# A four-batch transformer block with a selective scan: the front of the next batch moves into the second half of the running scan

## The chip, the cores and the metric

The kernel runs on one core of one Trainium2 chip. A core has engines that each work off their own list of instructions and wait for one another by semaphores: PE (TensorE, matmuls, with PEld for its weight loads), DVE (VectorE), ACT (ScalarE), POOL (GpSimd) and SP (SyncE, which here only issues DMA transfers). They share the on-chip memory SBUF; PE writes its results to the small memory PSUM. The metric is the device time of one execution in microseconds (us), as the median of three runs.

## The reference

Input is `x`, 4 batches of 512 tokens by 512 features, with two side inputs per batch, `fside` (512 x 512) and `ctx` (512 x 256). Four residual steps follow one another:

```python
x = x + _L0_xattn_ref(_layernorm(x), fside, ctx)     # int8 expert: quantize both sides, matmul, silu * up, quantize, matmul
x = x + _L0_ffn_ref(_layernorm(x), ...)              # gelu(h @ w1 + b1) @ w2 + b2, times the sigmoid of a router score
x = x + _L1_xattn_ref(ctx, _layernorm(x), ...)       # selective scan over ctx, gated by silu(layernorm(x))
x = x + _L1_ffn_ref(_layernorm(x), ...)              # softmax mixture of 8 low-rank maps
```

The third step is the one around which the kernel is built:

```python
x = einsum('ed,bld->bel', in_proj_w, ctx); u = silu(causal_conv4(x) + conv_b)
x_dbl = einsum('ke,bel->bkl', x_proj_w, u)           # rows: dt_lo (16), B (16), C (16)
delta = softplus(einsum('er,brl->bel', dt_proj_w, dt_lo) + dt_proj_b)
state_t = state_(t-1) * exp(delta_t * A) + (delta_t * u_t) * B_t
y_t = sum over the 16 states of state_t * C_t;  y = (y + D * u) * silu(z)
```

Nothing in it up to `y + D * u` depends on `x`: only the last product takes `z`, the layer norm of `x` after the first two steps. So the scan of a batch can run beside the first two steps of the same batch.

## The kernel before

**The scan.** For each batch the scan is cut into 64 steps: 16 states times 4 tiles of 128 channels (step i is state i // 4, tile i % 4). One step is a chain over four engines, each instruction over 128 channels and all 512 positions: POOL multiplies `du` (delta times u) by a row of B (`dbu`, L439), ACT makes the decay exp(delta * A) in PSUM (`decay`, L591), DVE runs the recurrence (L1153) and multiplies by a row of C (`cmul`, L1147), and POOL adds the result into `y` (`add_up`, L464). POOL forms the product three steps ahead of the sum (AHEAD = 3) in a ring of 8 buffers (RING = 8). The rows of B and C are spread over the 128 partitions by a matmul of PE with a 0/1 matrix: a row of C stays in PSUM (`bcC`, L805), a row of B goes through a PSUM bank (`bcB`, `cast_b`, L791) and is copied to one of two SBUF rows by ACT (`Bs`, `evac_b`, L586).

**The front of a scan.** Before the first step of a batch come: the transposed context (`ctx_t`), the input projection on PE with the convolution on DVE (`in_proj`, L1104: three multiply-adds for each of four tiles), the silu that makes `u` (`conv`), the x projection (`x_proj`) with DVE's split of the B and C rows in three bf16 parts (L1119 to L1124), the dt projection and the softplus (`dt_proj`, `soft`: ACT's relu and abs L560 and L561, exponential L566, 1 + e L568, DVE L1140, logarithm L570, then three POOL operations for each of four tiles, L446, L448, L450). The softplus is written as max(v,0) + log1p(exp(-|v|)).

**Buffers.** `delta`, `u`, `du` and `y` exist once. So the front of batch b waits for the scan of batch b-1 to be done with them, as in ACT's `in_proj` and POOL's softplus:

```python
after(act, "exp", b, 0)                    # all decays of the batches before b
def soft(b, when, piece):                  # POOL: twelve operations in one piece
    after(pool, "soft_v", b, 1)
    after(pool, "dt_proj_a", b, 2 * T + 3)
```

`after(eng, what, b, k)` makes an engine wait until `what` has been counted k times within batch b, so k = 0 means that all batches before b are done. `w1` of the first feed-forward layer lies in SBUF as two f16 halves (`w1_hl`), as high and low part.

**The order.** Five lists, one for each engine (`ORDER`), name the stages of one round in the order in which the engine's instructions are written. `walk` writes first the stages of batch 0 that are not late, then one round for each of the batches 1 to 3, in which stages that are late work for the batch before, and last the late stages of batch 3. Late before are the second half of the feed-forward layer (`up1`, `gelu1`, `dn1`, `route1`), the gate, the last layer, and the scan from step 53. Within an engine nothing overtakes: an instruction that waits holds up all that stand behind it. PE's results lie in four PSUM banks in two rings of two (`main`, `BANKS`).

So a steady round reads: scan steps 0 to 18 beside the quantized expert (`quant1`, `gateup`, `quant2`, `down`) and the last layer of the batch before; steps 19 to 63 beside the feed-forward layer (`up0`, `gelu0`, `dn0` for the first 256 tokens, `up1`, `gelu1`, `dn1` for the rest); then the gate of the finished scan (`gate_z`, `y_gate`, `y_add`), the front of the next one, and its layer norm and column maxima (`ln_q`, `cmax1`, `smooth1`).

## Time and profile before

| what | value |
|---|---|
| median of three runs | 1158.04 us (1157.3 to 1158.42) |
| profiled execution, own time | 1157.38 us |
| its span in the trace | 1155.6 us |
| mean granted TensorE clock, share of full speed | 0.858 |
| busy: PE, DVE, POOL, ACT | 75%, 73%, 66%, 57% of the span |
| DMA moved | 40.29 MB, mean 35 GB/s |

The profile follows one execution. Its 40 equal slices show the four batches as a pattern that comes back every nine slices (`POOL 0258669998285479997285479997275479997100`, the busy share in tenths): POOL is nearly full in three or four slices of each batch, drops to 2, and comes back. The first scan step of the third batch starts at 607.9 us of the trace and that of the fourth at 867.1; one steady batch is therefore 259.2 us. DVE's instructions at 816 to 867 us, between the last step of one scan and the first of the next, belong to the front, the gate, and the column maxima.

### The profile page before, as it was taken

What the parts mean: (1) busy time and instruction counts of PE and PEld (TensorE: products, weight loads), DVE (VectorE), ACT (ScalarE), POOL (GpSimd) and SP (SyncE); (2) the same over time, 40 slices, a digit from 0 to 9 for tenths busy, and PEclk for the clock granted to TensorE, in tenths of its full rate; (3) what the DMA queues carried; (4) which work ended last, traced back from release to release, by engine and by line L of the source; (5) the groups of instructions that cost most, each with busy time, mean ns of one, the idle gap of its engine ahead of it and who ended that gap; (6) DMA issues with size and microseconds to landing.
All of it is one profiled execution on the core that took longest, in us unless ns stands there. A gap on an engine that the chain in (4) does not pass through costs nothing. (4 is left out here: it accounts for less than half of the span.)

```text
span 1155.6 us, 12085 instructions
## 1 busy us (share of the span) xinstructions
PE 864.5 (75%) x3980; PEld 502.5 (43%) x3980; DVE 844.3 (73%) x1061; ACT 661.0 (57%) x946; POOL 762.4 (66%) x675
## 2 busy tenths in 40 slices
PE   5531437988876878988867878988867878989497
PEld 2220226555344436455334436454334447455243
DVE  4679897786678797776678897776688897774311
ACT  2629347858636357858636257858736258766120
POOL 0258669998285479997285479997275479997100
PEclk9755657999787898999877898999878998999779
DMA  8302110000000006000100006000100013000000
GB/s 225 144 2 81 65 55 1 1 1 1 4 34 1 1 2 236 1 1 1 36 2 0 1 5 233 1 1 1 37 1 0 1 54 130 1 1 1 0 1 36
DMA packets 25639, 40.29 MB, mean 35 GB/s; under 512 B 7061, under 2 KB 9657, under 8 KB 25066
## 3 DMA queue, kind: packets, MB, share of 16 engines
q1 hardware_dynamic: 25578, 39.54, 10.0%
q8 instruction: 31, 0.51, 0.2%
q14 instruction: 30, 0.25, 0.1%
HBM read 35.34 MB, written 4.19 MB: 34 GB/s over the span
## 5 line engine op out<-in xcount | busy, mean ns | idle before, releaser
L464 POOL TENSOR_TENSOR y<-y,ring 128x512 f32<-128x512 f32 x256 | 330.0, 1290 | 101.5 <-DVE ring L1147 101.4
L1153 DVE TENSOR_TENSOR_SCAN ring<-dA,ring 128x512 f32<-128x512 f32 x256 | 311.4, 1217 | 68.0 <-ACT dA L591 55.9
L439 POOL TENSOR_TENSOR ring<-du,Bs 128x512 f32<-128x512 f32 x256 | 331.8, 1298 | 3.6 <-ACT Bs L586 3.6
L591 ACT ACTIVATE dA<-delta,A_c 128x512 f32<-128x512 f32 x256 | 172.5, 686 | 143.9 <-DVE ring L1153 143.3
L939 PE MATMUL main<-late,fq 128*128 128x512 f32 x512 | 229.1, 604 | 0.0
L755 PE MATMUL main<-hb,w_hl 128*128 128x256 f16 x1536 | 187.2, 284 | 30.6 <-ACT fq L687 24.9
L1147 DVE TENSOR_TENSOR ring<-ring,bcC 128x512 f32<-128x512 f32 x256 | 169.6, 664 | 43.7 <-PE bcC L805 43.7
L755 PEld LDWEIGHTS main<-hb,w_hl 128*128 128x128 f16 x1536 | 154.5, 102 | 63.2 <-ACT fq L687 28.9
L939 PEld LDWEIGHTS main<-late,fq 128*128 128x128 f32 x512 | 99.6, 195 | 116.6 <-issue 114.4
L687 ACT ACTIVATE fq<-main,vecs,down_by 128x256 f32<-128x256 f32 x128 | 63.1, 562 | 5.9 <-PE main L755 5.3
L591 ACT ACT_TABLE_LOAD x44 | 56.5, 1283 | 17.2 <-DVE up_by L1061 16.4
L703 PE MATMUL main<-ident,xn 128*128 128x128 f32 x128 | 28.6, 397 | 45.9 <-DVE xn L1236 33.7
L805 PE MATMUL bcC<-bc,pick 96*128 96x512 bf16 x64 | 27.2, 426 | 47.7 <-DVE ring L1147 47.7
L987 PE MATMUL main<-UT,late 128*128 128x512 f32 x128 | 57.1, 594 | 1.0 <-ACT late L659 1.0
L755 PE MATMUL main<-V_hl,late 128*128 128x512 f16 x192 | 51.7, 428 | 3.7 <-DVE late L1325 2.8
L687 ACT ACT_TABLE_LOAD x40 | 51.3, 1283 | 5.1 <-PE main L755 4.4
L755 PE MATMUL main<-late,W_hl 128*128 128x512 f16 x192 | 49.4, 421 | 5.8 <-DVE late L1075 5.8
L1104 DVE SCALAR_TENSOR_TENSOR delta<-main,conv_c,delta 128x511 f32<-128x511 f32 (+2 forms) x48 | 35.4, 748 | 20.1 <-ACT delta L539 19.0
L586 ACT ACTIVATE Bs<-bcB 128x512 f32<-128x512 f32 x64 | 37.4, 584 | 21.2 <-PE bcB L791 18.4
L507 ACT ACTIVATE hb<-x,nmr_z,rs_z 128x512 f32<-128x512 f32 x16 | 12.1, 805 | 62.7 <-POOL nmr_z L422 62.7
L703 PE MATMUL main<-ident,late 128*128 128x128 f32 x128 | 24.6, 346 | 31.1 <-ACT late L516 25.4
L771 PE MATMUL main<-Bs,in_T 128*128 128x512 f32 x64 | 37.9, 745 | 11.5 <-DVE delta L1104 9.4
(221 smaller groups left out, 1244.1 us busy)
## 6 DMA issues: line engine op xcount, KB each, us to landing
late<-in_L_ffn_w_dram SPq DMA_DIRECT2D x5, 4096.0 KB, 13.5
x<-in_x_dram SPq DMA_DIRECT2D x4, 1024.0 KB, 7.1
fq<-in_fside_BxS2xS_dram SPq DMA_DIRECT2D x4, 1024.0 KB, 5.6
out_dram<-x SPq DMA_DIRECT2D x4, 1024.0 KB, 4.7
c_sb<-in_ctx_dram SPq DMA_DIRECT2D x4, 512.0 KB, 5.7
late<-in_L_ffn_V_dram SPq DMA_DIRECT2D x1, 1024.0 KB, 12.0
late<-in_L_ffn_U_dram SPq DMA_DIRECT2D x8, 128.0 KB, 5.5
y<-in_L_ffn_W_dram SPq DMA_DIRECT2D x1, 1024.0 KB, 5.9
```

What stands on the lines that cost most here:

```text
L439: nc.gpsimd.tensor_tensor(ring[:, i % RING, :], du[:, e, :], Bs[:, n % 2, :], ALU.mult).then_inc(sems["dbu"], 1)
L464: nc.gpsimd.tensor_tensor(y[:, e, :], y[:, e, :], ring[:, i % RING, :], ALU.add).then_inc(sems["ysum"], 1)
L586: nc.scalar.activation(Bs[:, n % 2, :], bcB[:], ACT.Copy).then_inc(sems["evB"], 1)
L591: nc.scalar.activation(dA[:, i % 2, :], delta[:, e, :], ACT.Exp, scale=A_c[:, e, n:n + 1]).then_inc(sems["exp"], 1)
L687: nc.scalar.activation(gT[:, f, :], src, ACT.Gelu_apprx_tanh, bias=b1_c[:, f:f + 1], scale=down_by[:, 0:1]).then_inc(sems[f"up{h}_a"], 1)
L703: return nc.tensor.transpose(dst, src, ident[0:src.shape[0], 0:src.shape[0]])
L755: m = nc.tensor.matmul(bank, left(a, k), right(c, k), start=(k == 0 and n == 0), stop=(k == DK - 1 and n == 2))
L771: m = nc.tensor.matmul(bank, in_T[:, k, e * P:(e + 1) * P], ctxT[:, k, :], start=(k == 0), stop=(k == CK - 1))
L939: m = nc.tensor.matmul(bank, gT[:, f, i * P:(i + 1) * P], w2_sb[:, f, :], start=False, stop=(f == FK - 1))
L987: m = nc.tensor.matmul(bank, vxT[:, i, j * P:(j + 1) * P], UT[:, j, :], start=(j == 0), stop=(j == T - 1))
L1147: nc.vector.tensor_tensor(r, r, bcC[:], ALU.mult).then_inc(sems["cmul"], 1)
L1153: nc.vector.tensor_tensor_scan(r, dA[:, i % 2, :], r, 0.0, ALU.mult, ALU.add).then_inc(sems["scan"], 1)
```

## The change

- `delta`, `du` and `y` exist twice, chosen by b % 2; `u` is gone (the silu is written into `y`, which D scales in place later). The temporaries of the front (`ctxT`, `xdbl`, `rest`, `mid`, and the softplus's `soft_w`) lie in `xn`, the buffer of the normalized tokens; the softplus's exponential lies in the new `du`. The three-part split of the B and C rows (`bc3`) exists twice. The column maxima go to `wsc_bc`, one after the other.
- So most stages of the front no longer wait for the end of the running scan but for that of the scan before it, and all five lists are new: the late part of the scan begins at step 32 or 33, and the front of the next batch stands behind it in the lists, between the steps 38 and 57. The softplus of POOL is four pieces of three operations instead of one of twelve.
- Rows of B: after the x projection ACT issues a DMA of the 16 rows to DRAM (`b_rows`), and for each row a DMA that spreads it from DRAM over the 128 partitions of `Bs` (`bring_b`). The matmul `cast_b`, the copy `evac_b` and the bank `bcB` are gone; the bank goes to the second ring of PE's results (`BANKS = (2, 3)`).
- `w1` no longer stays in SBUF: its split halves are written to DRAM once at the start (8 DMAs, `w1_parts`), and come back as 16 tiles a batch, each for one group of `up0` or `up1`, in a ring of four (`w1_r`, issued by SP as the groups free them).
- The down projection (`dn`) goes tile by tile rather than half by half, so that the first two of its pieces finish the first token tile. Small operations lose a padding column (9 to 8, 5 to 4, 3 to 2 columns).

```diff
+W1_SLOTS = 4
+BANKS = (2, 3)
-SCAN_TAIL = 53
...
-    "pool": pieces(("scan", 53, 8), ("gate_z", 0, 1), ("scan", 61, 3), ("scan_end", 0, 1), ("ln_q", 0, 1), ("soft", 0, 1),
+    "pool": pieces(("scan", 32, 22), ("ln_q", 0, 1), ("scan", 54, 3), ("soft", 0, 4), ("scan", 57, 1), ("gate_z", 0, 1),
...
-        w1_hl = sb("w1_hl", [P, 2, DK, F1], F16)
+        w1_r = sb("w1_r", [P, W1_SLOTS, 2, DK, 2 * P], F16)
...
-        delta = sb("delta", [P, T, L])
-        u = sb("u", [P, T, L])
-        du = sb("du", [P, T, L])
-        y = sb("y", [P, T, L])
-        W1_st, VT_st = y, xs[1]
+        delta = [sb(f"delta{k}", [P, T, L]) for k in range(2)]
+        du = [sb(f"du{k}", [P, T, L]) for k in range(2)]
+        y = [sb(f"y{k}", [P, T, L]) for k in range(2)]
...
-        soft_e = ring[:, 0:4, :]
-        soft_w = ring[:, 4:8, :]
+        soft_w = xn
...
-        bcB = psum("bcB", [P, L])
...
+            def load_w1(h):
+                def go(b, when, g):
+                    n = (2 * b + h) * GROUPS + g
+                    if n < W1_SLOTS:
+                        sp.wait_ge(w1_stored, 2 * DK * 16)
+                    else:
+                        then, at = divmod(n - W1_SLOTS, GROUPS)
+                        after(sp, f"up{then % 2}_p", then // 2, at + 1)
+                    sp.dma_start(w1_r[:, n % W1_SLOTS], w1_dram[g]).then_inc(w1_d[n % W1_SLOTS], 16)
+                return go
...
-            def soft(b, when, piece):
-
-                after(pool, "soft_v", b, 1)
-                after(pool, "dt_proj_a", b, 2 * T + 3)
-                for e in range(T):
...
+            def soft(b, when, e):
+
+                if e == 0:
+                    after(pool, "soft_v", b, 1)
+                    after(pool, "dt_proj_a", b, 2 * T + 3)
+                if True:
...
             def in_proj(b, when, piece):
-                after(act, "exp", b, 0)
-                after(act, "soft_g", b, 0)
-                after(act, "du_g", b, 0)
+                if b == 1:
+                    act.wait_ge(w1_stored, 2 * DK * 16)
+                after(act, "exp", b - 1, 0)
...
+                after(act, "x_proj_a", b, 1)
+                nc.scalar.dma_start(b_rows[b % 2][:, :], xdbl[0:NS, :]).then_inc(sems["b_rows"], 16)
...
             def dt_proj(b, when, piece):
-                after(act, "ysum", b, 0)
+                after(act, "dbu", b - 1, 0)
...
-            def evac_b(b, n):
-                after(act, "castB", b, n + 1)
-                if n < 2:
-                    after(act, "cmax1_p", b, n + 1)
...
+            def bring_b(b, n):
+                if n == 0:
+                    after(act, "b_rows", b, 16)
                 after(act, "dbu", b, (n - 1) * T)
-                nc.scalar.activation(Bs[:, n % 2, :], bcB[:], ACT.Copy).then_inc(sems["evB"], 1)
+                nc.scalar.dma_start(Bs[:, n % 2, :], b_rows[b % 2][n:n + 1, :].broadcast_to([P, L])).then_inc(sems[f"brow{n % 2}"], 16)
```

POOL's list around the end of the scan of the first batch, before: the last four sums into `y` (L464) stand ahead of the layer norm's statistics (`_q`) and the softplus of the next batch, of which the first of four tiles is shown (L446, L448, L450).

```order
L464 TENSOR_TENSOR y<-y,ring 128x512 x4
L417 TENSOR_SCALAR nm_q<-mv_q 128x4
L418 TENSOR_SCALAR ve_q<-mv_q 128x4
L420 TENSOR_TENSOR rs_q<-ve_q,half_c 128x4
L422 TENSOR_TENSOR nmr_q<-nm_q,rs_q 128x4
L446 TENSOR_TENSOR ring<-ring,du 128x512
L448 TENSOR_TENSOR delta<-delta,ring 128x512
L450 TENSOR_TENSOR du<-delta,u 128x512
```

The same place of POOL's list after the change, where the softplus is L471, L473 and L475 and works in the second buffers (`delta1`, `du1`, `y1`), while the running scan uses `du0` and `y0` (L463 the product, L490 the sum):

```order
L463 TENSOR_TENSOR ring<-du0,Bs 128x512
L490 TENSOR_TENSOR y0<-y0,ring 128x512
L471 TENSOR_TENSOR xn<-xn,du1 128x512
L473 TENSOR_TENSOR delta1<-delta1,xn 128x512
L475 TENSOR_TENSOR du1<-delta1,y1 128x512
L471 TENSOR_TENSOR xn<-xn,du1 128x512
L473 TENSOR_TENSOR delta1<-delta1,xn 128x512
L475 TENSOR_TENSOR du1<-delta1,y1 128x512
```

The softplus now stands behind the piece of step 56 and ahead of that of step 57, with four products and eight sums of the running scan behind it.

DVE's list between the last step of a scan and the first of the next, before: the last recurrence and the last two multiplications by C, the context's row maxima (`cmr`), the split of the B and C rows (`du` and `bc3`), the layer norm's statistics, the first half of the gate (`y<-y,hb`).

```order
L1153 SCALAR_TENSOR_TENSOR ring<-dA,ring 128x512
L1147 TENSOR_TENSOR ring<-ring,bcC 128x512 x2
L1163 TENSOR_REDUCE cmr<-Bs 128x2
L1165 TENSOR_SCALAR cmr<-cmr 128x3
L1167 RECIPROCAL cmr<-cmr 128x2
L1119 CAST bc3<-du 32x512
L1120 TENSOR_TENSOR du<-du,bc3 32x512
L1121 CAST du<-du 32x512
L1122 TENSOR_TENSOR du<-du 32x512
L1123 COPY bc3<-du 32x512
L1124 CAST bc3<-du 32x512
L1086 BN_STATS st_q<-x1 128x6 x4
```

The same place of DVE's list after the change, from the last multiplication by C of the old scan: the last router product (L1309) stands just ahead of it, then come the gate's statistics (`_z`), one column maximum (L1196), and the gate of both halves (L1132).

```order
L1309 SCALAR_TENSOR_TENSOR x0<-main,sig,x0 128x512
L1164 TENSOR_TENSOR ring<-ring,bcC 128x512
L1107 BN_STATS st_z<-x0 128x6 x2
L1110 BN_AGGR mv_z<-st_z 128x2 x2
L1196 TENSOR_REDUCE wsc_bc<-fq 128x512
L1132 TENSOR_TENSOR y0<-y0,hb 128x1024 x2
L1205 TENSOR_REDUCE mx<-main 128x4 x2
L1214 TENSOR_SCALAR mx<-mx 128x8
```

The context's maxima, the split of the rows and the statistics of `_q` have left this place for earlier ones in the scan, and the two halves of the gate stand together.

And right before the first recurrence of the next batch, DVE's list after the change. Before, the row `rm<-xn` was followed by the recurrence itself, and the product and maximum of `fq` and the four low halves (`late`) came behind it.

```order
L1240 TENSOR_TENSOR xn<-xn,main 128x2048
L1242 TENSOR_REDUCE rm<-xn 128x4
L1240 TENSOR_TENSOR fq<-fq,main 128x2048
L1242 TENSOR_REDUCE rm<-fq 128x4
L1096 SCALAR_TENSOR_TENSOR late<-main,late 128x512 x4
L1170 SCALAR_TENSOR_TENSOR ring<-dA,ring 128x512
```

Three kinds of quantization and last-layer work have moved ahead of the first step.

ACT's list in the second half of the scan after the change: the front's relu and abs of the dt projection (two of eight shown), a decay (L620), the DMA of the first row of B (L615), the softplus's exponential, sum and logarithm (L595, L600, L602), and two gelus of the old batch (L719) around the next decay.

```order
L589 ACTIVATE delta1<-main,vecs 128x512
L590 ACTIVATE du1<-main,vecs 128x512
L620 ACTIVATE dA<-delta0,A_c 128x512
L615 DMA Bs<-b_rows0 128x512
L595 ACTIVATE du1<-du1 128x2048
L600 ACTIVATE xn<-du1 128x2048
L602 ACT_TABLE_LOAD
L602 ACTIVATE xn<-xn 128x2048
L719 ACT_TABLE_LOAD
L719 ACTIVATE fq<-main,vecs,down_by 128x256 x2
L620 ACT_TABLE_LOAD
L620 ACTIVATE dA<-delta0,A_c 128x512
```

Before, these softplus rows stood behind the last decay of the scan, and no gelu came among them.

## Rows read from the trace of the kernel before

**Rows 1.** Busy time of the whole span by engine, with share and instructions

```profile
PE 864.5 (75%) x3980; PEld 502.5 (43%) x3980; DVE 844.3 (73%) x1061; ACT 661.0 (57%) x946; POOL 762.4 (66%) x675
```

**Rows 2.** Windows: stretch, us, busy by engine (instructions), clock, DMA share, GB/s

```profile
607.90:688.80 80.90, 67.08 (x294) 36.98 (x295) 69.39 (x91) 38.15 (x67) 44.14 (x34) 0.87 0.00 1
688.80:815.60 126.80, 106.55 (x588) 66.25 (x587) 95.69 (x118) 93.17 (x133) 111.31 (x97) 0.93 0.16 55
815.60:867.10 51.50, 37.82 (x103) 18.80 (x101) 36.48 (x52) 27.99 (x34) 30.90 (x32) 0.81 0.06 21
688.80:801.50 112.70, 96.66 (x570) 62.99 (x569) 85.80 (x104) 86.77 (x124) 110.04 (x96) 0.94 0.18 61
945.40:1076.20 130.80, 114.29 (x605) 69.88 (x603) 90.01 (x107) 87.14 (x123) 113.80 (x99) 0.95 0.11 41
```

**Rows 3.** Timeline of DVE in the turn: start, us, instruction [idle before]

```profile
809.98 4.54 DVE L1104 SCALAR_TENSOR_TENSOR delta<-main,conv_c,delta 128x511 f32<-128x511 f32 x6 [1.90 <-ACT delta L539]
...
816.74 1.22 DVE L1163 TENSOR_REDUCE cmr<-Bs 128x2 f32<-128x1024 f32 x1
...
824.93 1.19 DVE L1111 TENSOR_TENSOR y<-y,hb 128x1024 f32<-128x1024 f32 x1
...
867.14 1.21 DVE L1153 TENSOR_TENSOR_SCAN ring<-dA,ring 128x512 f32<-128x512 f32 x1
```

**Rows 4.** Timeline of POOL in the turn

```profile
816.30 2.49 POOL L464 TENSOR_TENSOR y<-y,ring 128x512 f32<-128x512 f32 x2 [13.45 <-DVE ring L1147]
825.10 1.11 POOL L417 TENSOR_SCALAR nm_q<-mv_q 128x4 f32<-128x4 f32 x1 [6.30 <-DVE mv_q L1089]
...
827.71 0.20 POOL L422 TENSOR_TENSOR nmr_q<-nm_q,rs_q 128x4 f32<-128x4 f32 x1
834.90 1.27 POOL L446 TENSOR_TENSOR ring<-ring,du 128x512 f32<-128x512 f32 x1 [6.99 <-ACT ring L570]
...
849.38 1.26 POOL L450 TENSOR_TENSOR du<-delta,u 128x512 f32<-128x512 f32 x1
```

**Rows 5.** Timeline of ACT in the turn

```profile
818.83 0.69 ACT L560 ACTIVATE delta<-main,vecs 128x512 f32<-128x512 f32 x1 [1.82 <-POOL y L464]
...
832.85 1.91 ACT L570 ACTIVATE ring<-ring 128x2048 f32<-128x2048 f32 x1 [1.16 <-DVE du L1140]
```

**Rows 6.** Groups by line: count | busy us, mean ns | idle before it, releasers

```profile
L755 PE MATMUL main<-hb,w_hl 128*128 128x256 f16 x1536 | 187.2, 284 | 30.6 <-ACT fq L687 24.9 <-DVE hb L1075 5.7
...
L1147 DVE TENSOR_TENSOR ring<-ring,bcC 128x512 f32<-128x512 f32 x256 | 169.6, 664 | 43.7 <-PE bcC L805 43.7
...
L586 ACT ACTIVATE Bs<-bcB 128x512 f32<-128x512 f32 x64 | 37.4, 584 | 21.2 <-PE bcB L791 18.4 <-POOL ring L439 2.8
...
L791 PE MATMUL bcB<-bc,pick 96*128 96x512 bf16 x64 | 27.6, 432 | 20.4 <-ACT Bs L586 20.4
...
L1179 DVE TENSOR_REDUCE Bs<-fq 128x512 f32<-128x2048 f32 x4 | 14.9, 3729 | 0.0
...
L1075 DVE SCALAR_TENSOR_TENSOR late<-main,late 128x512 f16<-128x512 f32 x16 | 11.0, 691 | 15.5 <-ACT late L613 15.5
...
L1140 DVE SCALAR_TENSOR_TENSOR du<-ring 128x2048 f32<-128x2048 f32 x4 | 9.2, 2290 | 13.2 <-ACT ring L568 13.2
...
L1225 DVE TENSOR_REDUCE rm<-fq 128x4 f32<-128x2048 f32 x4 | 9.1, 2286 | 0.1
...
L1223 DVE TENSOR_TENSOR fq<-fq,main 128x2048 f32<-128x2048 f32 x4 | 9.1, 2273 | 0.0
```

**Rows 7.** Two lines by themselves: shortest, median, longest in ns

```profile
L439 POOL TENSOR_TENSOR ring<-du,Bs x256: 1252/1269/2277, 68.8 to 1051.6; 128x512 f32<-128x512 f32 x128
...
L1230 DVE TENSOR_SCALAR sc<-rm x8: 173/192/3147, 100.4 to 923.2; 128x9 f32<-128x9 f32 x8
```

**Rows 8.** DMA issues: count, KB each, us from issue to landing

```profile
c_sb<-in_ctx_dram SPq DMA_DIRECT2D x4, 512.0 KB, 5.7
```

**Rows 9.** Timeline of SP's queue: start, us, the issuing instruction

```profile
431.81 0.37 SPq L380 DMA_DIRECT2D late<-in_L_ffn_w_dram  x1
```

More of the change, by code:

```diff
@@ new lines @@
+LATE = {"pe": {"dn0": 0, "dn1": 0, "hid": 0, "mix": 0, "out": 0, "scan": 33, "up0": 7, "up1": 0, "vt": 0, "vx": 0, "xt_x": 0, "y_add": 0},
+        "act": {"gate_z": 0, "gelu0": 6, "gelu1": 0, "keep": 0, "mix": 0, "norm_x": 0, "relu": 0, "scan": 32, "vt": 0, "xt_x": 0},
+        "dve": {"add": 0, "gate_z": 0, "ln_x": 0, "mix": 0, "mixed": 0, "route0": 0, "route1": 0, "scan": 32, "scan_end": 0, "xt_x": 0, "y_add": 0, "y_gate": 0},
+        "pool": {"gate_z": 0, "ln_x": 0, "scan": 32, "scan_end": 0},
+        "sp": {"store": 0, "w1a": 4, "w1b": 0}}
@@ L145 @@
 CHAINS = [[use for stage, k in ORDER["pe"] if ring_of(stage, k) == r for use in takes(stage, k)] for r in range(2)]
-CHAINS = [[("", 0)] * (-len(c) % BANKS) + c for c in CHAINS]
-SLOT = {use: BANKS * r + at % BANKS for r, chain in enumerate(CHAINS) for at, use in enumerate(chain)}
+CHAINS = [[("", 0)] * (-len(c) % n) + c for c, n in zip(CHAINS, BANKS)]
+SLOT = {use: sum(BANKS[:r]) + at % BANKS[r] for r, chain in enumerate(CHAINS) for at, use in enumerate(chain)}
 TURNS = CK + 3
@@ L290, in build @@
         ld_w1 = stack.enter_context(nc.semaphore("ld_w1"))
+        w1_stored = stack.enter_context(nc.semaphore("w1_stored"))
+        w1_d = [stack.enter_context(nc.semaphore(f"w1_d{k}")) for k in range(W1_SLOTS)]
         split_p, split_v, split_a, split_g = (stack.enter_context(nc.semaphore("split_" + e)) for e in "pvag")
@@ L590, in decay, with cast_go @@
                 after(act, "scan", b, i - 1)
-                nc.scalar.activation(dA[:, i % 2, :], delta[:, e, :], ACT.Exp, scale=A_c[:, e, n:n + 1]).then_inc(sems["exp"], 1)
+                nc.scalar.activation(dA[:, i % 2, :], delta[b % 2][:, e, :], ACT.Exp, scale=A_c[:, e, n:n + 1]).then_inc(sems["exp"], 1)
+            def cast_go(b, when, n):
+                bring_b(b, n)
             def scan_go(b, when, piece):
@@ L633, in go @@
                             after(act, "down_m", b, 0)
+                            after(act, "cmax1_p", b, 2)
                         else:
@@ L682, in go @@
                         else:
-                            after(act, "dn0_p", b, T)
+                            after(act, "dn0_p", b, T - 1)
+                    if group == GROUPS // 2 and h == 1:
+                        after(act, "dn0_p", b, T)
                     for f in (2 * group, 2 * group + 1):
@@ L912, in go @@
                 def go(b, when, group):
-                    if when == FIRST and h == 0 and group == 0:
-                        pe.wait_ge(split_g, DK)
+                    n = (2 * b + h) * GROUPS + group
+                    pe.wait_ge(w1_d[n % W1_SLOTS], 16 * (n // W1_SLOTS + 1))
                     if h == 0 and group == 0:
```

303 lines of the change are left out of this document (150 added, 153 removed).

## The prediction, made before the changed kernel was timed

> **What bounds the kernel now.** I read the busy table first: PE 75%, DVE 73%, POOL 66%, ACT 57% [rows 1]. No engine is full, so the average names no limit; the time lies in stages. The windows cut one steady batch into three stretches [rows 2]. The reader is to see who is full in each:
> - 607.9 to 688.8 (80.9 us, scan steps 0 to 18 with the quantized expert layer): DVE 69.4, PE 67.1, POOL only 44.1.
> - 688.8 to 815.6 (126.8 us, steps 19 to 63): up to 801.5 POOL is busy 110.0 of 112.7 us. It sets the pace, with two operations of about 1.22 us a step, back to back (the median of 1269 ns in [rows 7] overlaps a little with its neighbour).
> - 815.6 to 867.1 (51.5 us, no scan step at all): DVE 36.5, POOL 30.9, ACT 28.0. This is the turn from one batch to the next.
>
> The timelines of the turn show a chain of one engine after another [rows 3 to 5]. DVE's convolution (two blocks, the second one shown) holds up step 63, so POOL waits 13.45 us; then come the x projection, ACT's softplus, DVE's, ACT's logarithm and POOL's twelve softplus operations from 834.90 to 850.64, and around them the old batch's gate and residual. Step 0 of the next batch starts at 867.14. There are three such turns.
>
> **The change part by part.** The sum is made against the profiled execution, 1157.38 us (span 1155.6 plus 1.78 around it); the median of the runs is 1158.04, 0.06% higher.
>
> *The turn.* Second buffers of delta, du and y let the new front run in the scan's second half. Out of DVE's turn go everything from 816.74 to 824.93 (8.2 us), the softplus step (2.3) and one of two column maxima (3.7) [rows 3, 6]: 14.2. Into it, ahead of step 0, the order puts quantization's second product and reduction (2.3 + 2.3) and four low halves of 0.69 [rows 6]: 7.3. DVE's work there is 36.5 - 14.2 + 7.3 = 29.6. Its waits were 51.5 - 36.5 = 15.0; most were for the front, and what stays is the gate (POOL, then ACT) and the square root on POOL. I take 3.4, so 33 instead of 51.5: -18.5. Ends: 29.6 with no wait, 44.6 with all of them.
>
> *The first half.* It loses those 7.3 us, but idles 80.9 - 69.4 = 11.5 already, on results of PE and ACT. PE keeps its work there, so I give back 3.4: 77 instead of 80.9, -3.9 (ends 73.6 and 80.9).
>
> *The second half.* It takes the front in. On POOL nothing hides it, as POOL was full: 111.3 us of work [rows 2] plus 15.7 of softplus [rows 4], plus the short layer-norm steps of the new batch from 825.10 to 827.91 (four with gaps, 2.6 of work). POOL's idle 15.5 us stay in kind: 13.45 were the wait for the convolution, whose two blocks on DVE [rows 3] now stand after step 44, with three products already queued on POOL (3 x 1.22 = 3.7 less). New is a wait ahead of the softplus, whose first operation needs ACT's logarithm: 6.99 in the turn today [rows 4]; behind a POOL backlog I take 5. Queued behind that instruction are all later products and sums of the scan, and DVE, which runs at most three products ahead. Four sums rather than two are left when step 63 ends (-2.4). Together 111.3 + 15.7 + 2.6 + 15.5 - 3.7 + 5 - 2.4 = 144, +17.2 on 126.8. Ends: 127 with no POOL idle, 159 in the second rival.
>
> PE takes in 22 us of down projection and the two projections, which its 37.8 us of the turn were mostly spent on [rows 2], and keeps 106.6. That is near 140, also almost full, so PE gives no slack for more. ACT gains 8 table loads in the whole program by its order, and stays under both.
>
> One turn: 33 + 77 + 144 = 254 instead of 259.2, so -5.2; three turns, -15.6.
>
> *The rows of B.* 64 broadcast matmuls (432 ns) and 64 ACT copies (584 ns) go [rows 6]; ACT issues a DMA instead, at about SP's 0.37 us [rows 9]. On ACT this is 0.2 us a row, nothing on the path; on PE it frees 6.9 a batch, counted as cover. No row shows such a transfer landing. POOL needs the row, at the earliest, one scan, one multiplication by C and one sum after ACT issues it: 1.2 + 0.7 + 1.2 = 3.1 us [rows 3, 6, 4]. The nearest transfer, 512 KB, lands in 5.7 [rows 8], so it could be 2.6 late. In the second half POOL's queue holds three products and sums that need no new row, which covers that; for about five rows of the first half it costs up to 13 a batch, less what POOL idles there (80.9 - 44.1 = 36.8). I take 0, nearest to that idle; ends -3 and +13. The Trainium skill ("DMA: Bandwidth & Descriptors", "Anatomy of one DMA — SWDGE (gpsimd) path") fits about 2 us plus bytes over 436 GB/s for another queue; an estimate from it is 2.6 us for 256 KB, inside the 3.1. By the same fit 512 KB would take 3.2, and the row says 5.7, so the trace does not agree and the upper end stays.
>
> *The w1 tiles.* PE's up groups take 187.2/64 = 2.9 us each [rows 6]. A tile's slot is refilled while three others are used, 8.8 us, against 5.7 for a transfer of 512 KB, twice a tile [rows 8]. The cover is 3 us; without it each of 16 groups a batch would wait. I take 0 (ends 0 and +10 a batch, for a transfer twice as slow in part of them). The store of the split w1 runs once, long before the first up group: 0.
>
> *Start and end.* Ahead of the very first step the product and reduction are moved too (4.6), but DVE waits for w1's split there: +1 (0 to 4.6). The last batch has no front: from 945.4 to 1076.2 PE is busy 114.3 of 130.8 [rows 2], and ten casts of 0.43 leave it: -4. What follows 1076.2 keeps its chain.
>
> Sum: 1157.4 - 15.6 - 4 + 1 = 1138.8, so **1139 us**.
>
> **The rivals.**
> 1. *The overlap closes.* If the order puts the convolution and the logarithm where POOL has a backlog, both waits vanish: second half 111.3 + 15.7 + 2.6 - 2.4 + 2 = 129, a turn of 33 + 77 + 129 = 239, so -20 three times: 1157.4 - 60.6 - 3 = 1094. For it: POOL carries 44.1 + 111.3 + 30.9 = 186 us a batch [rows 2], far below 259. Against it: PE near 140 in the same stretch.
> 2. *Slower: the softplus blocks POOL's queue.* The place is the head of POOL's queue at step 57. If ACT is late, POOL stands for the whole chain from ACT's first softplus input at 818.83 to the logarithm's end at 834.76 [rows 5], 16 us instead of 5, and the convolution costs its 13.45 again: 144 + 11 + 3.7 = 159. A turn is then 33 + 77 + 159 = 269, +9.8 three times: 1157.4 + 29.4 - 3 = 1184. It decides from 149.2 in the second half, where the 22.4 us won elsewhere are used up, only 5.2 above my forecast. For it: ACT's part of the second half grows by the softplus, silu and projections on top of 93.2 us. Against it: 93.2 of 126.8 us leave ACT more than 30 there.
> 3. *A wash by DVE and POOL standing in each other's way.* A product on POOL takes 1.27 at the median and 2.28 at worst; a 9-column operation on DVE takes 0.19 and at worst 3.15 [rows 7]. The front brings eight DVE operations (six of the x projection, the softplus, one maximum) out of the quiet turn into POOL's full stretch. Eight meetings at up to 1.0 us are 4 to 8 more a turn: 1139 + 12 to 1139 + 24, so 1151 to 1163, about 1157. For it: all eight need only SBUF data, in part two operands. Against it: a meeting can miss. The Trainium skill ("SBUF — State Buffer", "SBUF: two separate sides") says that a DVE operation with two SBUF inputs and a GpSimd operation exclude each other for a whole instruction; the extremes of the two rows agree in kind, though POOL's worst is one operation longer by 1.0, not by a whole 2.3.
>
> **How the numbers follow.** Forecast 0.49 (its own range 1122 to 1152), first rival 0.19, second 0.19, third 0.13. The likeliest gives 1139. The range goes from 1090, just under the first rival, to 1170, halfway into the second; it also holds the ends of the rows of B (3 x 13 = 39, less what POOL idles). About 0.2% is what a measurement of this kernel can tell from no change, 1155.7 to 1160.4. Faster: the forecast nearly whole, the first rival, a part of the third: 0.70. Same: 0.09. Slower: the second rival and the rest: 0.21.
>
> **What would show it.** In the profile after: the stretch between step 63 of one batch and step 0 of the next at about 33 us, with no softplus in it; POOL's twelve softplus operations inside the scan, with a wait of about 5 us ahead; a wait of POOL of about 10 us at the convolution; the first half at 77; no wait of POOL for a row of B above 1 us, and none of PE for a w1 tile. I am wrong if the second half exceeds 149, if POOL waits for DMA in most rows, or if the turn stays above 45.

## The result and the profile after

The changed kernel takes 1096.14 us (median of four runs, 1095.15 to 1096.86) beside 1157.67 for the kernel before; the ratio is 0.9468 with a 95% interval of 0.9451 to 0.9484. That is 61.5 us less, where 18.7 less was forecast. The direction was right and the time lies in the stated range, but the gain is more than three times the forecast one. The profiled execution took 1096.68 us, with a span of 1094.9.

The busy table of the profile after answers [rows 1]; PE and ACT do less, DVE and POOL a little more, and every share rises because the span is shorter:

```profile
PE 827.3 (76%) x3916; PEld 491.0 (45%) x3916; DVE 850.7 (78%) x1061; ACT 639.3 (58%) x890; POOL 769.3 (70%) x671
```

The windows of the third batch answer [rows 2], with the same columns: steps 0 to 18, steps 18 to 63, and the turn.

```profile
585.70:648.40 62.70, 58.71 (x274) 32.21 (x274) 57.25 (x73) 33.44 (x58) 44.32 (x34) 0.93 0.15 52
648.40:797.40 149.00, 127.56 (x636) 75.25 (x635) 119.34 (x149) 108.51 (x145) 131.50 (x114) 0.91 0.32 106
797.40:827.90 30.50, 14.26 (x60) 11.31 (x58) 27.84 (x37) 11.88 (x17) 12.48 (x16) 0.64 0.12 50
```

The turn is 30.5 us, and DVE is busy for 27.84 of it. A cut at step 18 is no longer fair to the first half, though: DVE's block of 8.4 us that begins `down` stood ahead of step 18 and now stands behind it. The stages below are therefore cut at an instruction that both kernels have, DVE's first operation of `down` (L1274 before, L1291 after). The first row is the cut at `down` in the third batch before; the other three, of DVE's timeline after, are step 0, `down` and step 63 of the same batch:

```profile
680.41 2.85 DVE L1274 SCALAR_TENSOR_TENSOR xn<-main,sc,wsc_bc 128x512 f32<-128x512 f32 x4
```

```profile
585.67 1.22 DVE L1170 TENSOR_TENSOR_SCAN ring<-dA,ring 128x512 f32<-128x512 f32 x1
...
650.12 2.20 DVE L1291 SCALAR_TENSOR_TENSOR xn<-main,sc,wsc_bc 128x512 f32<-128x512 f32 x3
...
796.15 1.21 DVE L1170 TENSOR_TENSOR_SCAN ring<-dA,ring 128x512 f32<-128x512 f32 x1
```

In the same way every kernel's trace gives this table (us; "start" is the time of the very first step 0, "first" from step 0 to `down`, "second" from there to the end of step 63, "turn" from there to the next step 0, "tail" from the last step 63 to the end; where batches differ, the first halves of batches 1, 2, 3 are given):

| kernel | median | start | first | second | turn | last second | tail |
|---|---|---|---|---|---|---|---|
| before | 1157.7 | 94.7 | 72.2, 72.5, 69.8 | 135.2 | 51.5 | 122.0 | 96.7 |
| after | 1096.1 | 102.3 | 66.5, 64.5, 64.5 | 147.1 | 30.6 | 122.8 | 79.6 |
| front_turn | 1203.4 | 99.7 | 66.6, 66.5, 66.5 | 127.2 | 86.4 | 122.8 | 79.7 |
| before_first | 1217.1 | 99.2 | 83.2, 82.6, 82.5 | 134.5 | 59.5 | 121.3 | 98.1 |
| soft_1col | 1096.3 | 102.3 | 66.5, 64.8, 64.8 | 146.9 | 30.6 | 123.0 | 79.7 |
| pe_front_1col | 1095.8 | 99.7 | 66.5, 64.8, 64.8 | 147.1 | 30.6 | 122.9 | 79.7 |
| two_banks | 1273.0 | 100.2 | 82.6, 82.0, 82.7 | 179.6 | 31.6 | 149.3 | 81.8 |
| c_twice | 1105.1 | 100.5 | 64.4, 67.9, 64.3 | 149.0 | 30.7 | 125.4 | 79.4 |
| gelu_ahead | 1113.5 | 102.3 | 64.8, 64.6, 64.5 | 154.0 | 30.7 | 122.2 | 76.6 |
| gelu_spread | 1135.4 | 99.6 | 66.5, 66.5, 66.5 | 159.7 | 29.9 | 124.6 | 74.8 |
| front_8col | 1076.0 | 100.4 | 66.4, 64.3, 64.4 | 137.1 | 30.6 | 122.8 | 79.6 |
| w1_two_slots | 1182.0 | 99.7 | 66.5, 66.5, 66.5 | 170.9 | 30.6 | 141.4 | 77.7 |
| row1_early | 1096.5 | 102.4 | 66.5, 64.5, 64.5 | 147.1 | 30.6 | 122.8 | 79.6 |
| cast57 | 1090.2 | 100.4 | 66.5, 64.5, 64.5 | 147.1 | 30.7 | 122.1 | 74.5 |
| before3 | 1141.3 | 94.4 | 68.5, 70.6, 70.8 | 133.4 | 51.6 | 119.8 | 91.5 |
| before_first3 | 1155.1 | 99.9 | 67.8, 64.8, 67.9 | 134.1 | 58.9 | 119.6 | 90.1 |

Between the first two rows a round gets 20.9 shorter in the turn and 6.3 in the first half, and 11.9 longer in the second half: 15.3 less, three times. In the last batch the tail gets 17.1 shorter and the second half 0.8 longer. The start gets 7.6 longer and the first half of batch 0 (67.9 before, 61.9 after) 6.0 shorter, together 1.6 more. The sum is 45.9 + 16.3 - 1.6 = 60.6 less, and the spans differ by 60.7.

In the second half POOL waits for less than was assumed. The groups of waits after, for POOL and then for DVE, in the stretch 650 to 798 (total us, times, longest):

```profile
POOL y L490 <- DVE ring L1164: 8.7, 3, 7.3
POOL nm_f L441 <- DVE mv_f L1110: 6.0, 1, 6.0
POOL xn L471 <- ACT xn L602: 1.0, 1, 1.0
```

```profile
DVE ring L1164 <- PE bcC L828: 13.0, 6, 8.5
DVE ring L1170 <- ACT dA L620: 12.7, 7, 4.8
```

POOL stands 7.3 us at the convolution (13.45 in [rows 4]) and 1.0 ahead of the softplus (6.99 there). DVE now waits most for PE's broadcast of a row of C, once for 8.5 us, and for ACT's decays. The chain of waits after shows who holds the end of the second half (start, us, what):

```profile
763.55 3.03 DVE du L1157
766.58 0.02 issue
766.60 1.91 ACT xn L602
768.52 0.02 issue
768.54 1.28 ACT L719
769.82 0.01 issue
769.83 1.03 ACT fq L719 x2
770.86 0.14 issue
771.00 4.45 PE main L787 x24
775.45 6.87 PE main L960 x16
...
784.43 6.87 PE main L960 x16
...
791.52 6.88 PE main L960 x16
```

The softplus on DVE and ACT is in it, then a gelu that stands behind it in ACT's list, then PE's up projection (L787) and the rest of its down projection (L960), which ends 1.0 us behind step 63. POOL, which the forecast took as the pace of this stage, is not in it.

### The profile page after: what moved, and what is told of

Same layout as the page of the kernel before. It is cut to its first block, busy times and chain, and to the rows that moved or that the text cites. A ratio compares the mean times of both kernels' runs of the same rounds, so it can differ in the third digit from the quotient of the medians.

```text
span 1094.9 us, 12026 instructions
## 1 busy us (share of the span) xinstructions
PE 827.3 (76%) x3916; PEld 491.0 (45%) x3916; DVE 850.7 (78%) x1061; ACT 639.3 (58%) x890; POOL 769.3 (70%) x671
## 4 chain that ended last, share of the span: by engine, by line
PE 45%; DVE 22%; ACT 16%; issue 9%; POOL 6%; SPq 1%; DMA 0%; DVEq 0%; ACTq 0%; POOLq 0%
PE main L787 16%; PE main L960 15%; DVE ring L1170 4%; PE main L735 3%; ACT L719 3%; ACT fq L719 3%; ACT dA L620 3%; PE main L803 3%; DVE ring L1164 2%; PE main L1008 2%; DVE rm L1242 2%; ACT L620 2%; PE main L988 1%; POOL ring L463 1%; POOL y L490 1%
## 5 line engine op out<-in xcount | busy, mean ns | idle before, releaser
L490 POOL TENSOR_TENSOR y<-y,ring 128x512 f32<-128x512 f32 x256 | 338.3, 1324 | 52.0 <-DVE ring L1164 51.7
L463 POOL TENSOR_TENSOR ring<-du,Bs 128x512 f32<-128x512 f32 x256 | 331.2, 1295 | 24.6 <-DMA Bs<-b_rows 24.6
L620 ACT ACTIVATE dA<-delta,A_c 128x512 f32<-128x512 f32 x256 | 172.2, 687 | 158.0 <-DVE ring L1170 155.8
L960 PE MATMUL main<-late,fq 128*128 128x512 f32 x512 | 229.9, 603 | 0.0
L1164 DVE TENSOR_TENSOR ring<-ring,bcC 128x512 f32<-128x512 f32 x256 | 170.3, 665 | 62.2 <-PE bcC L828 62.1
L787 PE MATMUL main<-hb,w_r 128*128 128x256 f16 x1536 | 184.0, 281 | 18.1 <-ACT fq L719 12.2
L787 PEld LDWEIGHTS main<-hb,w_r 128*128 128x128 f16 x1536 | 153.6, 101 | 52.3 <-issue 28.4
L960 PEld LDWEIGHTS main<-late,fq 128*128 128x128 f32 x512 | 98.8, 194 | 115.9 <-issue 114.9
L828 PE MATMUL bcC<-bc,pick 96*128 96x512 bf16 x64 | 27.2, 425 | 55.8 <-DVE ring L1164 55.6
L719 ACT ACTIVATE fq<-main,vecs,down_by 128x256 f32<-128x256 f32 x128 | 63.1, 564 | 5.1 <-PE main L787 4.6
L454 POOL TENSOR_TENSOR sq<-rt,half_c 128x4 f32<-128x4 f32 (+1 forms) x8 | 6.9, 860 | 74.8 <-DVE rt L1223 45.5
L787 PE MATMUL main<-late,W_hl 128*128 128x512 f16 x192 | 51.0, 431 | 5.7 <-DVE late L1096 5.7
L787 PE MATMUL main<-V_hl,late 128*128 128x512 f16 x192 | 51.7, 427 | 0.0
L735 PE MATMUL main<-ident,late 128*128 128x128 f32 x136 | 26.4, 346 | 30.5 <-ACT late L542 25.1
L471 POOL TENSOR_TENSOR xn<-xn,du 128x512 f32<-128x512 f32 x16 | 20.3, 1266 | 38.7 <-ACT xn L602 38.7
L735 PEld LDWEIGHTS main<-ident,late 128*128 128x128 f32 x136 | 21.7, 181 | 37.8 <-ACT late L542 26.3
L787 PEld LDWEIGHTS main<-late,W_hl 128*128 128x128 f16 x192 | 20.5, 108 | 35.4 <-issue 11.3
```

Of the source, the lines that this page charges most:

```text
L463: nc.gpsimd.tensor_tensor(ring[:, i % RING, :], du[b % 2][:, e, :], Bs[:, n % 2, :], ALU.mult).then_inc(sems["dbu"], 1)
L490: nc.gpsimd.tensor_tensor(y[b % 2][:, e, :], y[b % 2][:, e, :], ring[:, i % RING, :], ALU.add).then_inc(sems["ysum"], 1)
L620: nc.scalar.activation(dA[:, i % 2, :], delta[b % 2][:, e, :], ACT.Exp, scale=A_c[:, e, n:n + 1]).then_inc(sems["exp"], 1)
L719: nc.scalar.activation(gT[:, f, :], src, ACT.Gelu_apprx_tanh, bias=b1_c[:, f:f + 1], scale=down_by[:, 0:1]).then_inc(sems[f"up{h}_a"], 1)
L735: return nc.tensor.transpose(dst, src, ident[0:src.shape[0], 0:src.shape[0]])
L787: m = nc.tensor.matmul(bank, left(a, k), right(c, k), start=(k == 0 and n == 0), stop=(k == DK - 1 and n == 2))
```

## The experiments

Each was timed beside the kernel before, whose median lay between 1158.09 and 1159.41 us there. Two questions were open: what the overlap is worth, and where the gain came from that the forecast had not put anywhere. "After" stands for the changed kernel.

**front_turn.** The front stages leave their places in the scan and stand behind the last down projection, in PE's list:

```diff
-("dn0", 1, 1), ("in_proj", 0, 2),
...
-("dn0", 2, 1), ("in_proj", 2, 1), ...
+("dn1", 3, 1), ("in_proj", 0, 4), ("x_proj", 0, 1), ("weights", 0, 1), ("dt_proj", 0, 1), ("weights", 1, 2), ("cmax1", 0, 2),
```

> The changed kernel (1096.1 us) with the front put back into the turn: in_proj, conv, x_proj, dt_proj and softplus stand behind the last step and the last down projection in all five lists; buffers, DMA rows of B, w1 tiles and all else stay. If the overlap is the whole gain of a round (15 us measured, three times), this costs 45 us: about 1141. If the overlap gives what the two stages show (turn -20.8, second half +11.8, so 9 a round), 27 us: about 1123. By the sum of the prediction (turn -18.5, second half +17.2) it is worth 1.3 a round: about 1100.

Measured 1203.44 us, ratio 1.0388 (1.0371 to 1.0405): 107 more than after, and more than any theory gave. The turn becomes 86.4 us and the second half 127.2. Written strictly in a row the front costs 55.8 in the turn, and in the scan 20, so the overlap is worth 36 a round against that order; the kernel before had already woven part of its front into other work, which is why its turn was 51.5. The first half stays at 66.5: its gain is not the overlap's.

**before_first.** The kernel before with the new first half of all lists, here PE's core:

```diff
-("scan", 7, 2), ("gateup", 0, 1), ("hid", 3, 1), ("scan", 9, 1), ("mix", 0, 1), ("scan", 10, 1), ("vx", 0, 1), ("cmax2", 0, 1),
+("scan", 9, 2), ("gateup", 0, 1), ("mix", 0, 1), ("vx", 1, 1), ("vt", 0, 1), ("vx", 2, 1), ("vt", 1, 1), ("cmax2", 0, 1),
```

> The kernel before (1157.7 us) with only the first half of the lists taken from the changed one: the last layer's vx, vt and out stand ahead of down, the second product and maximum of quantization and the low halves ahead of step 0; no double buffers, no DMA rows, two banks. If the order of the last layer is what shortens first half and tail, a batch loses 5 to 8 us four times: 1126 to 1138. If that order gains only with the third bank, the freed PE time or the overlap, it stays within 3 us: 1155 to 1161.

Measured 1217.14 us, ratio 1.0511 (1.0481 to 1.0541). Both theories missed: the order by itself is bad. Its first half is 82.6, with these waits of PE (third batch):

```profile
PE main L753 <- ACT late L615: 6.3, 2, 3.7
PE main L753 <- DVE late L1323: 4.2, 2, 3.8
PE main L985 <- DVE x L1329: 3.0, 1, 3.0
```

These are hidden-layer, vx and output matmuls (the last layer's) that wait for whoever still has to empty one of the two banks of the second ring. In the first half of after, PE's longest waits are these two. The first is for a bank of the first ring, which has two in all kernels (L658 empties it), the second for an operand; none is for the second ring:

```profile
PE main L840 <- ACT fq L658: 1.7, 2, 1.4
PE main L787 <- DVE late L1096: 1.4, 1, 1.4
```

**two_banks.** The changed kernel without its third bank in the second ring:

```diff
-BANKS = (2, 3)
+BANKS = (2, 2)
...
-("dn1", 0, 1), ("up1", 6, 1), ("weights", 1, 2), ("up1", 7, 1), ("dn1", 1, 1),
+("up1", 6, 1), ("weights", 1, 2), ("up1", 7, 1), ("dn1", 0, 2),
```

> The changed kernel (1096.1 us) with two banks instead of three in the second ring of PE's results; three places of the lists are bent so that two are enough (relu 2 ahead of quant1 1 on ACT, the first piece of dn1 behind the last two groups of up1 on PE, route0 0 ahead of in_proj on DVE). If the third bank is what lets the new order of the last layer run (first half 64.5 now, 82.6 where the same order had two banks), the first half grows by 10 to 17 us in four batches: 1136 to 1164. If the bank is worth nothing there, only the bends cost: 1096 to 1105.

Measured 1273.01 us, ratio 1.1012 (1.0978 to 1.1047), far above both theories. The first half grows to 82.4, as in before_first; the second to 179.6. The waits over the whole program, PE's first, DVE's below:

```profile
PE main L787 <- ACT fq L719: 72.5, 20, 9.4
```

```profile
DVE ring L1164 <- PE bcC L828: 191.0, 36, 15.9
```

With two banks a group of up waits until ACT has taken the one before, and the broadcasts of C behind it in PE's queue hold up DVE; after has 62.1 us of the latter. The bends of the order (three places of the lists had to move for two banks) may carry a part of the second half's growth; in the first half only one piece of ACT was moved.

**before3 and before_first3.** The kernel before with the rows of B by DMA and the freed bank in the second ring; then the same with the new first half of the lists.

```diff
-BANKS = 2
+BANKS = (2, 3)
...
-                nc.scalar.activation(Bs[:, n % 2, :], bcB[:], ACT.Copy).then_inc(sems["evB"], 1)
+                nc.scalar.dma_start(Bs[:, n % 2, :], b_rows[b % 2][n:n + 1, :].broadcast_to([P, L])).then_inc(sems[f"brow{n % 2}"], 16)
```

> The kernel before (1158 us) with two parts of the change alone: the rows of B by DMA from DRAM, and the bank that this frees given to the second ring (2, 3); its lists, single buffers and resident w1 stay. If the bank needs lists written for it, only PE's casts are saved and row 0 lands later at the turn: 1148 to 1162. If the bank alone shortens first half and tail, 6 us in four batches and 13 at the end: 1115 to 1130.

> before3 with the new first half of the lists, which in the kernel before, with two banks, cost 59 us (first half 82.6). If the third bank is what that order needs, the first half falls to 64 to 68 and with it 60 to 70 us of 1217: 1145 to 1160, with the turn at 59 as there. If something else of the change is needed, it stays at 1200 to 1217.

before3 took 1141.32 us, ratio 0.985 (0.9833 to 0.9868): 17 us less than before, below the first theory's range and above the second's. Rows and bank, priced at nothing in the forecast, are together worth 17 us with the old lists: 1 to 2 on average in each first and second half and 5 in the tail. How the 17 divide between the bank and PE's and ACT's saved work was not tried. before_first3 took 1155.05, ratio 0.9963 (0.9949 to 0.9976). This is what the first theory said. Its first half is 64.8 to 67.9 where the same order had 82.6 with two banks, and PE waits for no bank of the second ring. So the third bank, with the rows by DMA that free it, is what this order needs. What the order gains there (3 us) it gives back in the turn (58.9, the 7.3 us of moved work), and it pays only beside the overlap, which has the turn to spare. From before_first3 to after, which adds the second buffers with the overlap, the w1 tiles and the rest of the lists, 59 us go: 28 in each turn and 10 in the tail, against 13 more in each second half.

**c_twice.** Each broadcast of C done twice on PE:

```diff
+                    for again in range(2):
+                        m = nc.tensor.matmul(bcC[:], ...)
```

> The changed kernel with every broadcast of a row of C on PE done twice: 64 matmuls of 0.43 us more, as many as the change took out with the rows of B. If PE's time for them was worth what they took (6.9 us a batch), 20 to 28 us more: 1116 to 1124. If it only served as cover, as the prediction had it, under 8 us more: 1096 to 1104.

Measured 1105.08, ratio 0.9543 (0.9522 to 0.9564): 9 more for 27 us of PE work, a little above the range of the cover theory. Of the PE time that the rows of B gave back, about a third is worth something.

**soft_1col and pe_front_1col.** One engine's share of the front nearly removed:

```diff
+                    w = slice(0, 1 if b else L)
+                    nc.gpsimd.tensor_tensor(soft_w[:, e, w], soft_w[:, e, w], du[b % 2][:, e, w], ALU.subtract)
```

```diff
+                w = 4 if b else L
+                m = nc.tensor.matmul(bank[:, 0:w], in_T[:, k, e * P:(e + 1) * P], ctxT[:, k, 0:w], ...)
```

> The changed kernel with POOL's twelve softplus operations of batches 1 to 3 on one column instead of 512 (the values of delta and du are then not the reference's). It takes about 14 us of POOL's work out of each of three second halves. If POOL's work sets the second half, as the prediction's sum has it, 3 x 14 = 42 us go: about 1054. If the block lies beside a wait of DVE for PE (4.8 and 8.5 us at the same place), under 3 us a round go: 1087 to 1096.

> The changed kernel with the matmuls of in_proj, x_proj and dt_proj of batches 1 to 3 on 4 columns instead of 512 (their values are then not the reference's). It takes about 13 us of PE's work out of each of three second halves. If PE paces the second half now, 8 to 13 us a round go: 1057 to 1072. If POOL paces it, next to nothing goes: 1090 to 1096.

Both took no time out: 1096.33 (ratio 0.9462, 0.9448 to 0.9476) and 1095.81 (0.9455, 0.9441 to 0.9469). The windows of the same stage, first soft_1col, then pe_front_1col, columns as in [rows 2]:

```profile
649.80:796.70 146.90, 126.88 (x633) 75.00 (x634) 117.80 (x147) 107.69 (x144) 115.85 (x113) 0.91 0.31 103
```

```profile
647.20:794.30 147.10, 118.26 (x634) 74.21 (x635) 120.02 (x147) 107.71 (x144) 129.92 (x113) 0.90 0.31 104
```

POOL has 14 us less to do in one and PE 9 less in the other, and the stage is 147 us in both. In soft_1col POOL waits for DVE instead, 19.3 us where it was 8.7:

```profile
POOL y L491 <- DVE ring L1165: 19.3, 7, 9.1
```

So POOL's softplus does not set the second half, and PE's part of the front does not either. The theory that POOL paces it falls, and so does the one that PE's front does; PE's up and down projections stay in the chain above.

**front_8col.** The whole front of two batches on 8 columns, the same edit on all engines.

> The changed kernel with the whole front of batches 2 and 3 (in_proj, convolution, x and dt projection on PE, softplus on ACT, DVE and POOL) on 8 columns instead of 512; ACT's and DVE's copies of the x projection stay whole (the values of delta and du are then not the reference's). POOL's part alone and PE's part alone were each worth nothing. If the second half is held by several chains of nearly equal length that all run through the front, all of it together is worth what the second half shows (147 with, 127 without the front): 15 to 20 us in two rounds, 1056 to 1066. If the second half is held by something outside the front, under 4 us a round: 1088 to 1096.

Measured 1075.99, ratio 0.9289 (0.9274 to 0.9304). The two seconds that carry a small front take 137.1, so together the front's operations are worth 10 us in each, between the two theories. POOL's share alone and PE's alone are worth 0, all together 10. The traces say where the 10 are. These are ACT's last gelu and PE's last down projection of the third batch, first in after, then in front_8col:

```profile
775.95 0.56 ACT L719 ACTIVATE fq<-main,vecs,down_by 128x256 f32<-128x256 f32 x1
791.36 7.03 PE L960 MATMUL main<-late,fq 128*128 128x512 f32 x16
```

```profile
754.58 0.56 ACT L724 ACTIVATE fq<-main,vecs,down_by 128x256 f32<-128x256 f32 x1
769.99 7.03 PE L968 MATMUL main<-late,fq 128*128 128x512 f32 x16
```

In both, the down projection ends 21.9 us behind the gelu. Counted from `down`, the gelu ends at 126.4 us in after and at 116.3 in front_8col, 10.1 earlier, as much as the stage is shorter; in soft_1col it ends at 127.3 and in pe_front_1col at 126.0. So taking work off POOL or PE left ACT's last gelu where it was. ACT's and DVE's shares of the front, which lie ahead of that gelu, were not taken out alone, so whether one of them would bring the 10 by itself is not shown. The rest up to the 127 of front_turn was not divided further (the front's ACT table loads and DVE's and ACT's whole copies stay in this kernel).

**gelu_ahead and gelu_spread.** The gelus before ACT's softplus, and on PE the last two groups of up1 ahead of dn1; then also POOL's softplus in four places.

```diff
-("soft", 0, 1), ("gelu1", 5, 1), ("scan", 56, 1), ("gelu1", 6, 2), ("cast_go", 0, 1),
+("gelu1", 5, 3), ("scan", 56, 1), ("soft", 0, 1), ("cast_go", 0, 1),
```

```diff
-("scan", 54, 3), ("soft", 0, 4), ("scan", 57, 1), ("gate_z", 0, 1), ("scan", 58, 6),
+("scan", 54, 3), ("soft", 0, 1), ("scan", 57, 1), ("soft", 1, 1), ("scan", 58, 1), ("soft", 2, 1), ("scan", 59, 1), ("soft", 3, 1), ("gate_z", 0, 1), ("scan", 60, 4),
```

> The changed kernel with the last three gelu pieces ahead of ACT's softplus instead of behind it, and the last two groups of up1 ahead of dn1 on PE. If ACT's softplus (759 to 768.5 us in the trace of after) holds up dn1 through the gelus behind it, dn1 ends 3 to 5 us earlier in three rounds: 1081 to 1087. If POOL's softplus block, which then starts later, or DVE closes the gap, no gain: 1094 to 1100.

> gelu_ahead, and POOL's four softplus pieces spread between the scan pieces 57 to 59 instead of in one block. If the block on POOL is next to bind once the gelus are ahead, this gains 2 to 5 us a round over gelu_ahead: 1075 to 1085. If it is covered by other waits, it equals gelu_ahead within 3 us.

Both are slower than after, which neither theory had: 1113.54 (0.9637, 0.9603 to 0.967) and 1135.37 (0.9807, 0.978 to 0.9834). The second half is 154.0 in gelu_ahead. Its waits, POOL's and then DVE's, in the stretch 663 to 818:

```profile
POOL xn L471 <- ACT xn L602: 11.2, 1, 11.2
```

```profile
DVE ring L1170 <- POOL ring L463: 10.1, 2, 9.9
```

This is the mechanism of the forecast's second rival: ACT is late, POOL stands 11.2 us at the head of its softplus, and DVE waits 9.9 for the product that is queued behind it. It costs 7 us a round here, although the last gelu ends 10 us earlier. In the changed kernel the softplus is early enough by a small margin: POOL waits 1.0 there.

In gelu_spread that wait of DVE is gone, and another one costs more; ACT's and DVE's rows of the third batch are:

```profile
ACT xn L542 <- POOL delta L473: 16.1, 1, 16.1
```

```profile
DVE wsc_bc L1196 <- ACT xn L542: 15.8, 1, 15.8
```

The softplus keeps its temporaries in `xn`, and ACT's layer norm (L542) may write `xn` only when POOL's last piece is done. Spread out, that piece ends later, and DVE stands 15.8 us at the column maximum that reads `xn`, ahead of the scan's last steps. The second half is 159.7.

**w1_two_slots.** A ring of two tiles instead of four: `w1_r[:, n % 2]`, with semaphores and waits to match.

> The changed kernel with a ring of two tiles of w1 instead of four. With four, a tile of 512 KB has three other groups of up (8.8 us) to land in 4.0 us; with two it has one (2.9 us). If the cover is what makes the tiles free, groups that follow one another wait 1 to 3 us each, 8 to 10 of 16 a batch: 1130 to 1190. If tiles wait for nothing anyway, since PE stands between groups: 1096 to 1102.

Measured 1182.0, ratio 1.0203 (1.0182 to 1.0225), 86 more than after. PE now waits for the tiles:

```profile
PE main L787 <- DMA w_r<-w_parts: 76.5, 21, 17.0
```

With four slots the trace has no such wait. The cover of three groups is what makes the tiles free, as the first theory had it.

**row1_early.** ACT issues the second row of B ahead of `norm_x`:

```diff
-("scan", 0, 1), ("norm_x", 0, 1), ("xt_x", 0, 1), ("cast_go", 1, 1),
+("scan", 0, 1), ("cast_go", 1, 1), ("norm_x", 0, 1), ("xt_x", 0, 1),
```

> The changed kernel with ACT's DMA of the second row of B ahead of norm_x and xt_x instead of behind them; POOL waits 8.3 us for that row once a batch in the trace of after. If POOL's wait is on the path, up to 8 us in four batches: 1064 to 1090. If POOL's idle time in the first half costs nothing: 1094 to 1098.

Measured 1096.49, ratio 0.9459 (0.9443 to 0.9475). POOL's waits for rows, 8.3 us in three batches of after, are gone, and the time is the same.

**cast57.** PE's broadcast of C for step 57 two groups earlier, DVE's steps 58 and 59 ahead of the router product:

```diff
-("up1", 6, 1), ("weights", 1, 2), ("up1", 7, 1), ("dn1", 1, 1), ("scan", 54, 1), ("scan", 57, 1), ("dn1", 2, 1),
+("up1", 6, 1), ("scan", 54, 1), ("scan", 57, 1), ("weights", 1, 2), ("up1", 7, 1), ("dn1", 1, 1), ("dn1", 2, 1),
...
-("weights", 3, 1), ("route1", 0, 1), ("scan", 58, 3),
+("weights", 3, 1), ("scan", 58, 2), ("route1", 0, 1), ("scan", 60, 1),
```

> The changed kernel with PE's broadcast of the 15th row of C two groups earlier (behind up1 6 instead of dn1 1) and DVE's steps 58 and 59 ahead of the first router product, which takes away DVE's longest wait (8.5 us for that broadcast). If DVE's wait is on the path, 4 to 8 us in each of three rounds and the last batch: 1064 to 1084. If PE's dn1 and ACT's chain set the end of the second half, under 1 us a round: 1092 to 1098.

Measured 1090.15, ratio 0.9405 (0.9388 to 0.9423): 6 us less than after, the fastest of all that keep the whole computation. DVE's waits for a row of C fell from 13.0 us to 4.5 in the second half of the third batch, and the round did not move (147.1 and 30.7); 5 us came out of the tail of the last batch. DVE's wait of 8.5 us was worth nothing in a round, as the second theory had it; its time was missed, as it had put nothing in the tail.

## Why the prediction was wrong

Over the whole program the forecast's terms and what was measured at like cuts (between the same two instructions in both kernels) are, in us: turns -55.5 and -62.7, first halves -11.7 and -18.9, second halves +51.6 and +35.7, last batch -4 and -16.3, start +1 and +1.6. Two steps failed in kind: the rows of B were put at 0 without the bank that they free, and the second half was added up along POOL, which does not set it. The first halves and the last batch were mis-sized.

- **The turn.** It held, with DVE as the engine that fills it: 30.5 us for 33, with DVE busy for 27.84 where 29.6 was worked out, and no softplus in it.
- **The first half.** The term was too small: -6.3 a round for -3.9. What failed is the step that gave DVE's moved 7.3 us half back because PE keeps its work there. PE keeps its work there but not its idle time: it is busy for 59.9 of 72.5 us before and for 59.1 of 64.4 after, in the third batch. The new order allows that only with the third bank (before_first against before_first3).
- **The rows of B and the bank.** This is the item that was priced at 0 and is worth 17 us (before3). The forecast priced the casts, the copies and the DMA, and passed over the bank that they free, though the change says where it goes. With the new lists the bank is a condition: without it, and with the bends that this asks for, they cost 177 us more. The DMA itself was as cheap as taken: ACT's issue takes 0.33 us, and POOL's wait of 8.3 us, which the forecast excluded, comes of the row's place in ACT's list and costs nothing (row1_early).
- **The second half.** The sign was right, +11.9 for +17.2, but the mechanism was not, and three times 5.3 is the largest part of the miss, 16 us. POOL's work came out as worked out: at the cut at `down`, 114.7 us before plus 15.7, 2.6 and less 2.4 make 130.6, and the trace has 130.0. The waits were smaller: 1.0 for 5 ahead of the softplus, 7.3 for 9.75 at the convolution. And the sum itself did not apply, as taking POOL's softplus out changed nothing (soft_1col). What ends the stage is PE's last down projection, 22 us behind ACT's last gelu, which stands behind the softplus in ACT's list (front_8col). The forecast's near 140 for PE was too high as well: 127.6 of 149.
- **The w1 tiles.** The 0 held, and for the reason given (w1_two_slots). One statement there was false: a tile is 512 KB, as large as the transfer of [rows 8], not half of it. It landed in 4.0 us.
- **The last batch.** Measured by its own size this term failed most: -16.3 for -4. It counted ten casts of 0.43 us and let the rest stand. In the trace PE's last down projection now ends 3 us after step 63, where it ended 17 us after it. before3 gives 7 us of it by bank and rows. The other 9 belong to the new lists of the second half; which of their moves did it was not tried singly, though cast57 shows that one broadcast's place in PE's list is worth 5 us there.
- **Start.** +1 was forecast, and 1.6 was measured with the first half of batch 0 counted in. That they agree is luck: the start alone grew by 7.6, beyond the 4.6 that was the upper end, and the first half of batch 0, for which nothing was forecast, shrank by 6.0. before_first, with the same operations moved ahead of the first step, starts 4.5 later than before.
- **The rivals.** The time came out at the first rival's 1094, but not by its mechanism, so that is luck: only the wait at the softplus vanished, and the second half is 149 us rather than 129. The second rival's mechanism was made visible in gelu_ahead. Of the third a meeting can be seen, two rows of POOL and one of DVE:

```profile
763.15 1.28 POOL L463 TENSOR_TENSOR ring<-du,Bs 128x512 f32<-128x512 f32 x1
764.37 3.34 POOL L490 TENSOR_TENSOR y<-y,ring 128x512 f32<-128x512 f32 x1
```

```profile
763.47 3.10 DVE L1157 SCALAR_TENSOR_TENSOR du<-xn,du 128x2048 f32<-128x2048 f32 x1
```

POOL's sum takes 3.34 us instead of 1.27, and DVE's operation with two SBUF operands 3.10 instead of the 2.29 of its shortest case. The Trainium skill ("SBUF — State Buffer", "SBUF: two separate sides") says that such a pair exclude each other for a whole instruction; POOL's excess of 2.07 agrees with this better than the 1.0 of [rows 7] did: its sum ended 1.14 us behind DVE's operation, about its own length, and DVE's excess of 0.81 is about the 0.96 that POOL's product still ran when DVE's operation began. It is no explanation of the total: the mean of POOL's sum rose from 1290 to 1324 ns, 8.7 us over all 256, while 14 us less of POOL's work in each of three second halves changed nothing (soft_1col).

The rows of B landed in 3.4 us and the w1 tiles in 4.0, by the profile's list of DMA issues:

```profile
w_r<-w_parts SPq DMA_DIRECT2D x64, 512.0 KB, 4.0
...
Bs<-b_rows ACTq DMA_DIRECT2D x64, 256.0 KB, 3.4
```

The Trainium skill's fit for another queue ("DMA: Bandwidth & Descriptors", "Anatomy of one DMA — SWDGE (gpsimd) path") gave an estimate of 2.6 and 3.2 us; both transfers took 0.8 longer, so the measurement decides. The fit is nearer to them than the 5.7 of [rows 8] from which the upper end was taken.

## What to carry to other kernels

List every resource that a change sets free, buffers and banks as well as time, and ask which waits end by it: here one bank (with the list changes that its lack asks for) decided whether a new order was 5% better or 10% worse. Where several engines are about 80% busy or more in a stage, busy time does not name the one that sets it: follow the last instruction of the stage back through the lists, and ask which of its predecessors a removal would move. Cut stages at an instruction that both kernels share, not at a step number that a new order moves.
